# DRAM tiles in 8 KB runs, alternating down order with four kept tiles, and the second pass's activation sums on VectorE

**Profile.** The page is one execution under the profiler, slowest core; times in us unless marked ns, Lnnn a source line. Parts: engine busy times, 40 slices in busy tenths (PEclk is TensorE's granted clock), DMA queues, the critical chain, the costliest instruction groups (busy, mean ns, idle before and its releaser), DMA issues.

```text
span 3410.6 us, 53171 instructions; the slowest of 8 cores (3382.5 to 3410.6 us)
## 1 busy us (share of the span) xinstructions
PE 3196.2 (94%) x17024; PEld 1536.1 (45%) x17024; DVE 2274.9 (67%) x3355; ACT 930.2 (27%) x1654; POOL 594.7 (17%) x499
## 2 busy tenths in 40 slices
PE   3789979999959999999999999899999999999996
PEld 1345545555524444444444444344444444444442
DVE  4688757666517765676677676878757766666766
ACT  2477757576501111110111011022111101101111
POOL 0222203122100000002101201722100030021025
PEclk9999989999979999999999999999999999999998
DMA  9899999997892225225423625578452263245266
GB/s 224 143 165 168 159 156 117 141 118 109 116 172 87 87 99 210 87 87 210 161 87 141 230 87 149 210 259 270 170 190 87 87 252 124 89 181 196 87 223 234
DMA packets 298331, 525.94 MB, mean 154 GB/s; under 512 B 83920, under 2 KB 231504, under 8 KB 255440
## 3 DMA queue, kind: packets, MB, share of 16 engines
q0 software_dynamic: 177552, 285.26, 37.0%
q1 hardware_dynamic: 120512, 237.27, 24.7%
HBM read 386.21 MB, written 100.66 MB: 143 GB/s over the span
## 4 chain that ended last, share of the span: by engine, by line
PE 83%; DMA 5%; SPq 4%; issue 3%; DVE 3%; ACT 2%; POOL 0%; DVEq 0%; POOLq 0%; ACTq 0%
PE bk L484 64%; PE pj L398 13%; SPq L1214 2%; PE pv L450 2%; DMA x<-x 2%; PE ptp L434 2%; DMA acc<-acc_scr 2%; SPq L1167 1%; PE scw L418 1%; DMA lnwb<-lnw 1%; DVE sc L671 0%; ACT p L1006 0%; DVE x L636 0%; DMA s_scr<-srow 0%; PE scw L419 0%
## 5 line engine op out<-in xcount | busy, mean ns | idle before, releaser
L484 PE MATMUL bk<-xb,wqd 128*128 128x512 bf16 x3072 | 704.5, 379 | 0.0
L1067 ACT ACTIVATE dh<-bk 128x512 f32<-128x512 f32 x192 | 114.5, 596 | 1404.6 <-PE bk L484 1404.4
L484 PE MATMUL bk<-xb,wp 128*128 128x512 bf16 x2048 | 483.6, 379 | 0.0
L484 PE MATMUL bk<-xb,wr 128*128 128x512 bf16 x2048 | 464.4, 379 | 0.9 <-DVE dh L801 0.9
L484 PEld LDWEIGHTS bk<-xb,wqd 128*128 128x128 bf16 x3072 | 300.6, 98 | 362.4
L484 PE MATMUL bk<-fb,wqd 128*128 128x512 bf16 x1536 | 360.9, 385 | 30.7 <-DVE acc L796 30.6
L398 PE MATMUL pj<-xn2T,wring 128*128 128x512 bf16 x1344 | 317.9, 382 | 2.1 <-DVE t L648 2.1
L484 PEld LDWEIGHTS bk<-xb,wr 128*128 128x128 bf16 x2048 | 200.3, 98 | 242.8 <-issue 1.4
L484 PEld LDWEIGHTS bk<-xb,wp 128*128 128x128 bf16 x2048 | 200.4, 98 | 241.6
L1380 POOL DMA_DIRECT2D wr<-wgu x128 | 68.7, 537 | 1298.5 <-PE bk L484 1284.3
L398 PE MATMUL pj<-qa,wring 128*128 128x512 bf16 x1024 | 248.3, 392 | 41.3 <-DVE srow L667 40.4
(11 more groups left out here) (96 smaller groups left out, 3664.1 us busy)
## 6 DMA issues: line engine op xcount, KB each, us to landing
wr<-wgu POOLq DMA_DIRECT2D x128, 1024.0 KB, 5.1
wr<-wd POOLq DMA_DIRECT2D x64, 1024.0 KB, 5.1
acc_scr<-acc SPq DMA_DIRECT2D x56, 1024.0 KB, 4.7
acc<-acc_scr SPq DMA_DIRECT2D x56, 1024.0 KB, 7.0
wring<-wq POOLq DMA_DIRECT2D x32, 1024.0 KB, 15.7
wring<-wo POOLq DMA_DIRECT2D x32, 1024.0 KB, 13.3
x<-x SPq DMA_DIRECT2D x16, 1024.0 KB, 10.7
s_scr<-srow SPq DMA_DIRECT2D x64, 256.0 KB, 7.9
```

The costliest lines, as they stand in the source:

```text
L484: ins = pe.matmul(ps[:], left[:, k, :], right(u, blk, k), start=(start and k == 0), stop=(k == 7), skip_group_check=True)
L1067: s.activation(dh[u % 3][:, 0, :], x_bank(u)[:], AF.Copy, bias=0.0, scale=1.0).then_inc(x1_done, 1)
```

**Timings so far.**

- time, median of 2 runs: 3430.81 us (3412.84 to 3448.77)
- profiled execution, its own time: 3412.13 us
- its span, slowest core (7): 3410.6 us
- spans of the 8 cores: 3382.5 to 3410.6 us
- TensorE busy: 3196.2 us (94%)
- VectorE busy: 2274.9 us (67%)
- ScalarE / GpSimd busy: 930.2 us (27%) / 594.7 us (17%)
- DMA: 525.94 MB, mean 154 GB/s
- acc_scr stores / loads: 56 / 56 of 1024 KB

**Computes.**

```python
# S = 16384 tokens, D = 2048, 16 heads of 128, 4 KV heads, window 512, INTER = 8192
xn = layernorm(x)
s  = attention(xn)            # RMS norm, q/k/v, rotary, banded softmax over 512 back, @ wo
gate = silu((xn @ w_gate) * s_gate)     # int8 weights, a scale per output feature
up   = (xn @ w_up) * s_up
g  = silu(((gate * up) @ w_down) * s_down)
y  = x + s * g
```

**Modification.** Each tile of s, x, and y in DRAM becomes a contiguous [128, 2048] f32 block (16 of them, so one run of 8 KB per partition, where a partition's data was two runs of 4 KB); the host stages x and reads y in that order. The down tiles of odd chunks run in the order 4 to 7, 0 to 3, so that the last four tiles of a chunk are the first four of the next: they stay in their acc buffers, and are neither stored nor loaded in between. The activation sums of the second pass move from GpSimd to VectorE, one in each of the last five down units of the first pass, in two halves around make_e. In the last eight units the accumulator load is issued ahead of the loads of s and x instead of behind them.

```diff
+def down_order(c):
+    return [0, 1, 2, 3, 4, 5, 6, 7] if c % 2 == 0 else [4, 5, 6, 7, 0, 1, 2, 3]
 def ffn_units():
...
             if c < 3:
                 seq += [("G", p, c + 1, 0), ("U", p, c + 1, 0)]
-            seq += [("D", p, c, h) for h in range(8)]
+            seq += [("D", p, c, h) for h in down_order(c)]
     return seq
...
+DOWNS = [unit for unit in UNITS if unit[0] == "D"]
+def turn(dn):
+    return dn % 8
+def stored(dn):
+    kind, p, c, h = DOWNS[dn]
+    return turn(dn) < 4 or c == 3
+def loaded(dn):
+    kind, p, c, h = DOWNS[dn]
+    return c > 0 and turn(dn) >= 4
 def tile_stores(dn):
-    return dn // 4 + (4 if dn >= 32 and dn % 4 in (0, 3) else 0)
+    own = sum(1 for e in range(dn % 4, dn, 4) if stored(e))
+    return own + (4 if dn >= 32 and dn % 4 in (0, 3) else 0)
+def tile_loads(dn):
+    return sum(1 for e in range(dn % 4, dn + 1, 4) if loaded(e))
+def down_unit(dn):
+    return PLACE[DOWNS[dn]]
...
 def own_slot(u):
     kind, p, c, j = UNITS[u]
-    return kind == "D" and c == 3 and j == 0
+    return kind == "D" and c == 3 and j == down_order(3)[0]
...
     su_in = dt("su", [128, 64], F32, kind="ExternalInput").ap()
     sd_in = dt("sd", [128, 16], F32, kind="ExternalInput").ap()
-    xt_in = dt("xt", [D, TOK], F32, kind="ExternalInput").ap()
+    xt_in = dt("xt", [16, 128, D], F32, kind="ExternalInput").ap()
     lnw_in = dt("lnw", [128, D], F32, kind="ExternalInput").ap()
...
     xn_dram = dt("xn_scr", [TOK, D], BF16, kind="Internal").ap()
-    s_dram = dt("s_scr", [D, TOK], F32, kind="Internal").ap()
+    s_dram = dt("s_scr", [16, 128, D], F32, kind="Internal").ap()
     acc_dram = dt("acc_scr", [8, 128, D], F32, kind="Internal").ap()
-    y_out = dt("y", [D, TOK], F32, kind="ExternalOutput").ap()
+    y_out = dt("y", [16, 128, D], F32, kind="ExternalOutput").ap()
...
                 pe.wait_ge(xcomb_done, n)
             elif kind != "D":
-                pe.wait_ge(xcomb2_done, 10)
+                pe.wait_ge(xcomb_done, 5 + 2 * n)
...
                             xb[:, b, :, :].rearrange("p k t -> p (k t)"), op).then_inc(xcomb_done, 1)
+        def next_right_x(n, hf):
+            if n == 0 and hf == 0:
+                for i in (3, 2):
+                    v.wait_ge(xb_landed[i], 32)
+            if n in (1, 2) and hf == 0:
+                v.wait_ge(xb_landed[2 - n], 32)
+            dst, a, b, op = ((3, 6, 4, ALU.subtract), (0, 4, 1, ALU.add), (2, 5, 1, ALU.subtract),
+                             (5, 5, 4, ALU.add), (6, 6, 1, ALU.add))[n]
+            ks = slice(4 * hf, 4 * hf + 4)
+            v.tensor_tensor(xb[:, dst, ks, :].rearrange("p k t -> p (k t)"),
+                            xb[:, a, ks, :].rearrange("p k t -> p (k t)"),
+                            xb[:, b, ks, :].rearrange("p k t -> p (k t)"),
+                            op).then_inc(xcomb_done, 1)
+        def sum_of(u):
+            if u >= NU or UNITS[u][:3] != ("D", 0, 3):
+                return None
+            n = turn(nth(u, "D")) - 3
+            return n if n >= 0 else None
         def fused(u, blk, src, i):
...
             kind, p, c, j = UNITS[u]
             dn, t = acc_of(u)
+            if loaded(dn):
+                v.wait_ge(acc_landed[dn % 4], 16 * tile_loads(dn))
+                return
             if c:
-                v.wait_ge(acc_landed[dn % 4], 16 * (nth_later(u) // 4 + 1))
+                before = down_unit(dn - 4)
+                if c == 1:
+                    v.wait_ge(firstcopy_done, 2 * nth_first(before) + 2)
                 return
...
             if u + 1 < NU:
                 left_p(u + 1)
+            if sum_of(u) is not None:
+                next_right_x(sum_of(u), 0)
             if u < NU:
                 make_e(u)
+            if sum_of(u) is not None:
+                next_right_x(sum_of(u), 1)
             if 1 <= u <= NU:
...
                 n = 8 * (4 * p + c) + j
                 if n >= 9:
-                    s.wait_ge(m6_done, PLACE["D", (n - 9) // 32, (n - 9) % 32 // 8, 7] + 1)
+                    last = (n - 9) % 32 // 8
+                    s.wait_ge(m6_done, PLACE["D", (n - 9) // 32, last, down_order(last)[7]] + 1)
                 if n == 5:
...
             w = prior(t, "O")
             sp.wait_ge(wo_evicted, w + 1)
-            sp.dma_start(out=s_dram[128 * j:128 * (j + 1), 512 * b:512 * (b + 1)],
+            at = 1024 * (j % 2) + 512 * (b % 2)
+            sp.dma_start(out=s_dram[8 * (b // 2) + j // 2][:, at:at + 512],
                          in_=srow[w % 3][:]).then_inc(s_stored[w % 3], 16)
...
         def hid_rows(t, p, h):
-            return t[256 * h:256 * (h + 1), 1024 * p:1024 * (p + 1)].rearrange(
-                "(i r) t -> r i t", r=128)
+            return t[8 * p + h]
         def tile_rows(t):
-            return t[:, :, :].rearrange("p (i t) n -> p i (t n)", i=2)
+            return t[:, :, :].rearrange("p q t -> p (q t)")
         def load_acc(u):
             kind, p, c, h = UNITS[u]
-            if c == 0:
+            dn = nth(u, "D")
+            if not loaded(dn):
                 return
-            dn = nth(u, "D")
             sp.wait_ge(tile_stored[dn % 4], 16 * tile_stores(dn))
             sp.dma_start(out=acc[dn % 4][:], in_=acc_dram[h].rearrange("p (q t) -> p q t", t=512)
                          ).then_inc(acc_landed[dn % 4], 16)
         def load_early_c(n):
             i = 3 * (n % 2)
-            sp.wait_ge(tile_stored[i], 16 * (8 + n // 2))
+            sp.wait_ge(tile_stored[i], 16 * (5 + n // 2))
             sp.dma_start(out=acc[i][:], in_=acc_dram[n].rearrange("p (q t) -> p q t", t=512)
...
             if n >= 3:
                 sp.wait_ge(sg_done, 2 * (8 + n - 3) + 2)
-            sp.dma_start(out=xb_tile(n % 3).rearrange("p (i t) -> p i t", i=2),
-                         in_=hid_rows(s_dram, 1, n)).then_inc(srl_landed[n % 3], 16)
+            sp.dma_start(out=xb_tile(n % 3), in_=hid_rows(s_dram, 1, down_order(3)[n])).then_inc(srl_landed[n % 3], 16)
         def load_x_rows(n):
             if n >= 3:
                 sp.wait_ge(y_done, 2 * (8 + n - 3) + 2)
-            sp.dma_start(out=xb_tile(3 + n % 3).rearrange("p (i t) -> p i t", i=2),
-                         in_=hid_rows(xt_in, 1, n)).then_inc(xrl_landed[n % 3], 16)
+            sp.dma_start(out=xb_tile(3 + n % 3), in_=hid_rows(xt_in, 1, down_order(3)[n])).then_inc(xrl_landed[n % 3], 16)
         def store_tile(u):
             kind, p, c, h = UNITS[u]
             dn = nth(u, "D")
             t = acc[dn % 4]
             if ends(u):
-                sp.wait_ge(y_done, 2 * (8 + h) + 2)
+                sp.wait_ge(y_done, 2 * (8 + turn(dn)) + 2)
                 sp.dma_start(out=hid_rows(y_out, 1, h), in_=tile_rows(t)
                              ).then_inc(tile_stored[dn % 4], 16)
+                return
+            if not stored(dn):
                 return
...
         for dn, u in enumerate(downs):
             kind, p, c, h = UNITS[u]
-            if (p, c, h) == (0, 3, 0):
+            if (p, c) == (0, 3) and turn(dn) == 0:
                 sp.wait_ge(m6_done, u)
                 load_xb(1, 6, 1, 0, 3)
                 load_xb(1, 4, 0, 0, 2)
                 load_xb(1, 1, 1, 1, 1)
                 load_xb(1, 5, 0, 1, 0)
-            if (p, c, h) == (1, 0, 0):
+            if (p, c) == (1, 0) and turn(dn) == 0:
                 for i in range(4):
-                    sp.wait_ge(tile_stored[i], 16 * 8)
+                    sp.wait_ge(tile_stored[i], 16 * 5)
                 for i in range(3):
...
                     if n < 7:
                         load_early_x(n + 1)
-            if (p, c, h) == (1, 3, 0):
+            if (p, c) == (1, 3) and turn(dn) == 0:
                 sp.wait_ge(m6_done, u)
                 for n in range(3):
                     load_s(n)
                     load_x_rows(n)
             store_tile(u)
-            if ends(u) and h + 3 < 8:
-                load_s(h + 3)
-                load_x_rows(h + 3)
             if dn + 3 < len(downs):
                 load_acc(downs[dn + 3])
+            if ends(u) and turn(dn) + 3 < 8:
+                load_s(turn(dn) + 3)
+                load_x_rows(turn(dn) + 3)
         for i in range(4):
-            sp.wait_ge(tile_stored[i], 16 * tile_stores(64 + i))
+            sp.wait_ge(tile_stored[i], 16 * (tile_stores(60 + i) + 1))
...
                          ).then_inc(wr_landed[u % 3], 16)
-        def right_x(h):
-            if h == 1:
-                for n in range(4):
-                    gp.wait_ge(xb_landed[n], 32)
-            dst, a, b, op = ((3, 6, 4, ALU.subtract), (0, 4, 1, ALU.add), (2, 5, 1, ALU.subtract),
-                             (5, 5, 4, ALU.add), (6, 6, 1, ALU.add))[h - 1]
-            for hf in range(2):
-                ks = slice(4 * hf, 4 * hf + 4)
-                gp.tensor_tensor(xb[:, dst, ks, :].rearrange("p k t -> p (k t)"),
-                                 xb[:, a, ks, :].rearrange("p k t -> p (k t)"),
```

(22 more changed lines are left out.)

**Forecast.** TensorE was taken to set the pace in the gated half. From 3430.8 us, 12 at the sums, 11 at the end and some 2 for the clock came off, 25 in all: 3406 us, range 3382 to 3426.

**Effect.** The kernel now needs 1.0% less time.

| | before | after |
|---|---|---|
| time, median of 18 and 19 runs | 3424.9 us | 3388.35 us |
| ratio after to before | | 0.9896 (95% interval 0.9868 to 0.9923) |
| span of the profiled execution, slowest core | 3410.6 us (core 7) | 3386.7 us (core 3) |
| spans of the 8 cores, mean | 3392.9 us | 3360.8 us |

The account below looks back on a forecast made before the run.

Parts of the forecast that it names:

- The two places: TensorE idle in the gated half: 13.3 us around the second pass's activation sums, 13.0 us at the end.
- one that the prediction had put aside: At the end: at least 3 MB per tile (s, x and y) still move, near the rate reached now.
- 12 us and some clock forecast: Around the second pass's activation sums: 12 of 13.3 us idle saved, plus part of some 2 us for the clock.
- VectorE's sums would be hidden: Last five down units of the first pass: VectorE at 0.81 of its time with the sums, so they fit.
- The forecast of 2.6 us per unit: VectorE's added sum in each of five down units: two halves at 1.31 us, 13.1 us over some 60.
- one mechanism: Around the activation sums: GpSimd waits for four transposed blocks and sums them, so the weight load behind comes late; TensorE idles 13.3 us.
- 11 us forecast: At the end: 11 of 13.0 us TensorE idle saved by four kept tiles and the other four accumulator loads issued earlier.
- 2 us forecast in all: In both idle stretches: a clock of 0.90 to 0.96 comes back, worth some 2 us more.
- What was rightly put aside: Outside the two idle places: accumulator traffic falls but TensorE doesn't wait for it, and attention doesn't change; no gain counted.

**Why the prediction was right on the whole, and which steps missed.**

The forecast was 3406 us, 25 us less, within 3382 to 3426; the kernel took 3388.35 us, and the ratio of 0.9896 is about 36 us less. The two places were right. In the middle the size came out a little low, and one link of the path to TensorE was another than the one named. At the end the forecast was half of what was measured, and the main cause there was one that the prediction had put aside. That the time lies within the range owes something to its width of 44 us.

**Main causes.** The middle, from the first gated matmul to the last one on xb, fell from 2240.5 to 2225.2 us, because the second pass's activation sums (xb) left GpSimd: with them put back on GpSimd it was 2240.5 us again. The end, from there to the last matmul, fell from 125.4 to 104.7 us, and most of it by the DRAM layout of s, x and y: with the old layout alone put back it was 116.0 us.

**The sums: 12 us and some clock forecast, 15.3 us measured.** That VectorE's sums would be hidden was right: TensorE was busy for 50.00 of 50 us from 2100 to 2150 and from 2150 to 2200 us. The forecast of 2.6 us per unit was short of the mark, though. VectorE's timeline of the kernel after shows 2.29 us for a half beside GpSimd's own addition and 1.21 for the other, 3.5 together, and there was still room:

```profile
2143.46 2.29 DVE L800 TENSOR_TENSOR xb<-xb 128x2048 bf16<-128x2048 bf16 x1
...
2146.27 1.21 DVE L800 TENSOR_TENSOR xb<-xb 128x2048 bf16<-128x2048 bf16 x1
```

The prediction named one mechanism: GpSimd waits for the transposed blocks and sums them, and the weight load behind it comes late. The wait is there, but the link to TensorE is another, and the wait is half of the cost. What was waited for behind it is GpSimd's own addition into the accumulator tile. In the timeline of the kernel before (core 7) that addition runs only after the first sum, VectorE stands idle for 9.69 us until it is done, and the load that GpSimd issued at 2132.71 and that landed 6.10 us later is first read at 2147.80, by a sum that didn't wait:

```profile
2132.71 0.57 POOL L1380 DMA_DIRECT2D wr<-wd  x1
...
2134.53 1.26 POOL L1407 TENSOR_TENSOR acc<-acc,dh 128x512 f32<-128x512 f32 x1
...
2135.90 0.69 DVE L863 TENSOR_TENSOR acc<-acc,bk 128x512 f32<-128x512 f32 x1 [9.69 <-POOL acc L1407]
...
2147.80 1.38 DVE L741 TENSOR_TENSOR wp<-wr 128x2048 bf16<-128x2048 bf16 x1
```

With the sums on GpSimd but begun only when the blocks had landed, the middle was 2233.0 us: the wait costs 7.5 us (2240.5 - 2233.0) and the rest 7.8 us (2233.0 - 2225.2). The rest is the two engines side by side. In the kernel before VectorE's weight sums take 3.86 and 5.07 us beside one of GpSimd's activation sums (its two halves together 8.52 us), where they take 0.68 and 1.22 alone, while the addition of one operand in PSUM and one in SBUF, beside the same sum, keeps its 0.69 us:

```profile
2164.66 8.52 POOL L1391 TENSOR_TENSOR xb<-xb 128x2048 bf16<-128x2048 bf16 x2
```

```profile
2164.80 0.69 DVE L863 TENSOR_TENSOR acc<-acc,bk 128x512 f32<-128x512 f32 x1
2165.41 3.86 DVE L752 TENSOR_TENSOR wqd<-wr 128x1024 bf16<-128x1024 bf16 x1
2169.20 5.07 DVE L753 TENSOR_TENSOR wqd<-wr 128x2048 bf16<-128x2048 bf16 x1
```

The sign of it stood in the windows before: VectorE busy for 48.80 of 50 us in a down stretch, where 29.47 is normal, was read past; both windows have 39 VectorE instructions. The Trainium skill, page "SBUF — State Buffer", section "Who interferes with whom", says that a VectorE instruction with two SBUF inputs contends with a GpSimd one that reads SBUF, and that one with at most one SBUF input, outside the 2-port modes, doesn't. The trace agrees: 3.86 and 5.07 us for two SBUF inputs, 0.69 us for one.

**The end: 11 us forecast, 20.7 us measured.** This is the step that failed in size. The prediction gave the gain to the four kept tiles and to the accumulator load issued first, and held that s, x and y would go on at about the rate reached before. Undone one at a time in the kernel after, the kept tiles gave back 1.6 us, the order of the issues (the accumulator load ahead of s and x) 7.3 us, and the layout 11.3 us. Taken in turn from the kernel before, the layout is 12.6 us (125.4 to 112.8), the order 6.5 (to 106.3) and the kept tiles 1.6 (to 104.7). The 1.6 us is no more than the spread among cores (102.6 to 106.4 us in the kernel after).

What the layout did is that a tile of s, x or y became one block of 1 MB instead of pieces of rows 8 KB apart. Longer runs did not do it: with 1 MB blocks whose partitions are two runs of 4 KB the end was 105.5 us. In 60 us of the busiest stretch (means of the cores) the queues moved 300 GB/s before, 301 with the old layout put back, 327 with blocks in 4 KB runs, and 331 in the kernel after, each with the DMA engines 0.95 to 0.98 busy. In the kernel before TensorE waited at the end for accumulator tiles while the DMA engines were that busy, so a rate 10% higher fits the shorter stage; in the kernel after it had hardly a wait before the last tile. The Trainium skill, page "DMA: Bandwidth & Descriptors", section "Latency and other measured facts", tells of slower copies at row pitches of a large power of two and advises to lay tiles out contiguously. Its slow case, 164 GB/s at a pitch of 2 MiB against 207 at 512 KiB, lies far above the 8 KB here. In these runs contiguous tiles were faster than rows at 8 KB too, 327 and 331 GB/s against 301. Why the rows were slower in DRAM no run here shows.

**The clock: 2 us forecast in all, some 5 us measured at the end alone.** The idle of TensorE in the end fell by 15.6 us on average (22.8 to 7.2 us, taken from 30 us into the stretch), and the stage by 20.7. The other 5.1 us are mostly matmuls at half clock behind the waits; behind one of 2.08 us they kept their 1.89 us. TensorE's timeline of the kernel before (core 7), eight matmuls after 4.57, 2.08 and 3.37 us of waiting, and the windows around the first (clock in the third column from the right):

```profile
3330.29 3.57 PE L484 MATMUL bk<-fb,wqd 128*128 128x512 bf16 x8 [4.57 <-DVE acc L796]
...
3363.77 1.89 PE L484 MATMUL bk<-fb,wqd 128*128 128x512 bf16 x8 [2.08 <-DVE acc L796]
...
3379.38 3.47 PE L484 MATMUL bk<-fb,wqd 128*128 128x512 bf16 x8 [3.37 <-DVE acc L796]
```

```profile
3330.00:3334.00 4.00, 3.71 (x9) 1.31 (x10) 4.00 (x5) 0.00 (x0) 4.00 (x2) 0.50 0.72 286
3334.00:3342.00 8.00, 8.00 (x36) 3.51 (x35) 2.34 (x3) 1.15 (x1) 2.34 (x3) 0.95 0.91 271
```

A granted clock of 0.50 is 1.2 GHz of 2.4. The slowed group costs 1.7 us more than its normal 1.89 (3.57 - 1.89), and the slowest core of the kernel after has one such group, at its last tile, where the slowest core of the kernel before had four.

**What was rightly put aside.** The accumulator traffic elsewhere costs nothing: with no tile kept, which is 24 more stores and 24 more loads of 1 MB, the middle stayed at 2225.1 us. Attention didn't change beyond its spread.

**What to carry to other kernels.**

Where a stage is paced by DMA, count its bytes, but look at how a tile lies in DRAM too: with tiles as contiguous blocks the queues moved 10% more per us here than with rows, and that was worth more than fewer loads. Where an engine's share is far above its normal in one window (48.80 of 50 us against 29.47) with as many instructions, they got longer; look at their durations before judging a neighbour to be harmless. In a queue that is served in order, the transfer that someone waits for goes first, and work that another engine waits for, here GpSimd's additions, doesn't belong behind a wait for something else. A step named in the chain that ended last need not be the one that was waited for: look at when its data is first read.

**What the hardware showed that was not expected.**

- VectorE's bf16 sums of two SBUF operands mostly took 3.85 to 5.08 us beside a GpSimd sum of two SBUF operands, against 0.68 and 1.22 us alone. One of the kernel before took 7.85 us, about as long as both halves of GpSimd's sum beside it (8.04 us).
- A 1 MB tile as one DRAM block in 4 KB runs was as fast as in 8 KB runs (105.5 against 104.7 us for the end), while rows 8 KB apart were slower (116.0 us).
- A store of y landed in 12.9 us with the old layout put back and in 6.8 us in the kernel after, and the accumulator loads beside it, whose own layout was the same, in 17.4 and 12.9 us (means over the cores of each core's median in the end stage).
